# A small vision transformer on eight cores: low parts of weights kept apart on GpSimd and VectorE, and more filler matmuls

## The chip, the cores and the metric

The kernel runs on the eight NeuronCores of one Trainium2 chip. Each core takes one image of a batch of eight through the whole network; nothing is exchanged between cores, and all read the same weights from HBM. The time is device microseconds of the slowest core, from one execution; the time before is the median of three runs. Engines are named as in the profile: PE (TensorE), PEld (its weight loads), DVE (VectorE), ACT (ScalarE), POOL (GpSimd), SP (SyncE, which only issues DMA here).

## The reference

All in float32, one image per core, S = 66 tokens (2 class tokens, 64 patches) of D = 192.

```python
h = concat(cls_tok, cls_embedding, patches @ W + b + pos)          # 66 x 192
h = h + complex_attention(layernorm(h))     # "encoder": 12 heads, scores = |complex product|, softmax, context
x = layernorm(h)
for i in range(4):
    nx = rmsnorm(x, ln1[i]);  q, k, v = nx @ attn_q[i], nx @ attn_k[i], nx @ attn_v[i]     # 192 -> 768, 12 heads of 64
    x = x + softmax(q @ k.T + rel_bias) @ v @ attn_o[i]
    nx = rmsnorm(x, ln2[i])
    y = relu(nx @ ffn_wi[i]) @ ffn_wo[i]                           # 192 -> 768 -> 192
    if i in (1, 3):                                                # 8 experts, top 2 of softmaxed gate logits
        y = y + sum(cw[:, e] * (gelu(nx @ w1[e]) @ w2[e]) for e in range(8))
    x = x + y
return h + rmsnorm(x, ln_f)
```

## The kernel before

Every engine has one hand-written instruction stream; semaphores alone order them. Each engine works in order, so an instruction that waits holds all that is written behind it.

**Weights.** Matmuls run in a single-pass float32 form, so a weight is used as two parts: high (rounded) and low (weight minus high), and a product is x_hi·w_hi + x_hi·w_lo + x_lo·w_hi. All weights but the output projections ("o") are 52 blocks of 128 x 1152, numbered in the order of use: layer 0 has blocks 0 to 4 (qk0, qk1, v, w1, w2), layer 1 blocks 5 to 25 (qk0, qk1, v, then w1 and w2 of the dense block and eight experts), layer 2 blocks 26 to 30, layer 3 blocks 31 to 51. SP loads block m into raw slot m % 8 and waits for the low part of block m - 8 before (line 311), in order, with the "o" matrices in the same queue. ACT copies the high part into split slot m % 10 (`high_parts`, L744, which the profile shows as L723). The low part (`low_parts`, L269) is a subtraction of two SBUF tensors, done by DVE for even m and by POOL for odd m. Each engine's stream says where its parts stand: `low_parts(engine, wait_on, parity, at, upto)` does those below `upto`. In a layer `first` is the number of its block qk0 plus 10: 10, 15, 36 and 41.

**Stages.** First the patch embedding, a layer norm, the encoder (products, sums of squares L955, square root, subtraction of the maximum L964, exponential, transposes, context), a second layer norm (L887), then four layers. A layer transposes the normalised rows (`x_transposes`), makes q and k in two halves (`rows_main`, `rows_rest`; ACT scales the keys, DVE the queries; PE transposes both and ACT copies them back), takes row maxima on DVE (L991), exponentials on ACT, transposes them, makes the context and the output projection, and adds the residual on DVE (L1006). Then the second norm and either a dense block (`dense_rows_out`, layers 0 and 2) or a dense block and eight experts (layers 1 and 3; `turn` transposes hidden rows, `down` multiplies them with w2). In an expert layer DVE takes the two largest gate logits (`two_largest`, a 66x1 subtraction L905), ACT an exponential, DVE the experts' weights cw (`expert_weights`, L917). The root of each norm is POOL's (L336, L337), and ACT and DVE wait for it (rstd_ready).

**Fillers.** `warmth(n, where)` issues n matmuls of 128x512 zeros in bf16 (L398) into a bank that nobody reads.

**Where the low parts stand before.** POOL: blocks 1 and 3 around the second layer norm, then after each root of a layer. DVE: blocks 0 (and nothing else) in the encoder; in a layer after `x_tail` (up to first - 7), after the queries (first - 5), after the context (first - 3), after the second `x_tail` and before the wait for the root (first - 1), between the halves of `hidT_lo` in a dense block (first + 1), after each expert.

Of the kernel before, what the change touches and what calls it, by code (L numbers as in the profile page):

```python
# [98 lines left out]
def vit_tower(nc, weights, patches, tok_w, rows, wcomplex, buckets, features, out):  # L99
    with ExitStack() as ctx:  # L100
# [112 lines left out]
        hid_d_ready, hTd_ready, diff_ready, lg_read = (sem(n) for n in ("hid_d_ready", "hTd_ready", "diff_ready", "lg_read"))  # L213
# [43 lines left out]

        def low_done(m):

            return lo_ready[m % 2], m // 2 + 1  # L260

        def low_parts(engine, wait_on, parity, at, upto):

            upto = min(upto, len(SPLITS))
            for m in range(at, upto):
                if m % 2 == parity:
# [61 lines left out]
        def _(pool):  # L328
# [34 lines left out]
            done(nc.gpsimd.tensor_copy(bias_split[:, 0], bias[:, :]))  # L363
            nc.gpsimd.tensor_tensor(bias_split[:, 1], bias[:, :], bias_split[:, 0].bitcast(F32), ALU.subtract).then_inc(bias_ready, 1)
            split_at = low_parts(nc.gpsimd, pool, 1, 0, 2)
# [3 lines left out]
            split_at = low_parts(nc.gpsimd, pool, 1, split_at, 4)  # L369
            for layer in range(LAYERS):  # L370
                for which in (1, 2):
# [4 lines left out]
                    split_at = low_parts(nc.gpsimd, pool, 1, split_at, first - 2 if which == 1 else first + 1)  # L376
# [7 lines left out]
        def _(pe):  # L384
# [24 lines left out]
            def rows_rest(k, banks, parts, fulls, between=None):  # L409
# [8 lines left out]
                if between:  # L418
                    between()
                pe.wait_ge(xd_ready, 2 * k + 1)  # L420
                for b in range(2):
                    mm(outs[b], xT_lo[:, 0, :], hi[:, b * HALF:(b + 1) * HALF], False, False)
                for b in range(2):
                    mm(outs[b], xT_lo[halves[b], 1, :], hi[halves[b], F:F + HALF], False, True).then_inc(fulls[b], 1)
# [97 lines left out]
            warmth(8, big[3])  # L522
            for g in range(2):

                pe.wait_ge(exp_ready, g + 1)
                probs_T(g)
            for g in range(2):
# [7 lines left out]
            for layer in range(LAYERS):  # L535
                k = ln_no(layer, 1)
                if layer == 0:
                    pe.wait_ge(bias_ready, 1)
# [70 lines left out]
                warmth(8 if layer == 0 else 1, big[0])  # L609
# [33 lines left out]
                def dense_rows_out():  # L643
# [3 lines left out]

                    pe.wait_ge(hid_a_ready, hid_a_count(layer, 0))
                    tiles_T(tp[0], hid[n % 2], firsts).then_inc(hT_full, 1)
                    warmth(1, sc[0])  # L650
# [68 lines left out]
        def _(act):  # L719
# [69 lines left out]
            for layer in range(LAYERS):  # L789
# [4 lines left out]
                split_at = high_parts(split_at, first - 2)  # L794
# [48 lines left out]
        def _(dve):  # L843
# [65 lines left out]
            def expert_weights(i):  # L909
# [7 lines left out]
                done(nc.vector.tensor_tensor(cw[:, :], cw1[:, :], cw2[:, :], ALU.add))  # L917
# [43 lines left out]
            for g in range(2):  # L961

                dve.wait_ge(root_ready, 2 * (g + 1))
                nc.vector.tensor_tensor(prob[:, g], prob[:, g], bcast(mx[:, g], S), ALU.subtract).then_inc(sub_ready, 1)  # L964
            for g in range(2):
                done(inverse_sums(g, g + 1))
# [10 lines left out]
            for layer in range(LAYERS):  # L977
                k = ln_no(layer, 1)
                first = split_no("qk0", layer) + SPLIT_SLOTS
                x_tail(k)  # L980
                split_at = low_parts(nc.vector, dve, 0, split_at, first - 7)

# [164 lines left out]
```

## Time and profile before

| | |
|---|---|
| median of 3 runs | 230.8 us (230.06 to 233.85) |
| the profiled execution | 231.03 us; span of its slowest core 229.5 us |
| spans of the eight cores | 221.0 to 229.5 us |
| granted PE clock, mean of each core | 0.885 to 0.940 |
| busy on core 1 | PE 197.3 us (86%), DVE 134.9 (59%), ACT 116.7 (51%), POOL 93.1 (41%) |
| DMA | 35.38 MB, mean 154 GB/s |

A span goes from the first to the last instruction of a core; the time is a little longer. PE's granted clock is 1.00 or 0.50 of 2.4 GHz. An engine's idle time costs something only where the chain that ended last goes through what it waits for.

### The profile page before, as it was taken

The numbers are of one execution on the slowest core, as the hardware profiler recorded it, in microseconds if no ns is written. First come the engines' busy times: TensorE is split into PE (matmuls) and PEld (weight loads), VectorE is DVE, ScalarE is ACT, GpSimd is POOL, SyncE is SP. The second block draws the span as 40 slices with busy tenths as digits, with TensorE's granted clock in tenths as the row PEclk, the third lists the DMA queues.
The fourth block names the chain that finished last, engine by engine and source line by source line (L and its number), as shares of the span: only waits on it lengthen the run. The fifth ranks groups of instructions, "written<-read, shape, count | busy, mean of one in ns | idle before, by whom it ended". The sixth has DMA issues, their size and how long they took to land.

```text
span 229.5 us, 4660 instructions; the slowest of 8 cores (221.0 to 229.5 us)
## 1 busy us (share of the span) xinstructions
PE 197.3 (86%) x1480; PEld 125.0 (54%) x1480; DVE 134.9 (59%) x264; ACT 116.7 (51%) x191; POOL 93.1 (41%) x73
## 2 busy tenths in 40 slices
PE   6779077998989899789999969799898995999991
PEld 2325062465555665347767935474655552776790
DVE  0135926446652614888999863644725578987452
ACT  0068285136627553298864643753256719983300
POOL 4103605750345004739653824005350291999001
PEclk9999755599999958958999988958999998899998
DMA  5958994236573200508589992616641051830000
GB/s 141 273 204 186 289 329 164 60 145 208 186 226 116 93 3 10 197 9 302 190 262 337 317 348 98 208 16 202 204 151 47 3 157 53 261 150 3 0 3 12
DMA packets 9837, 35.38 MB, mean 154 GB/s; under 512 B 1957, under 2 KB 2195, under 8 KB 9813
## 3 DMA queue, kind: packets, MB, share of 16 engines
q1 hardware_dynamic: 9813, 35.07, 48.1%
q8 instruction: 13, 0.21, 0.4%
q14 instruction: 11, 0.09, 0.1%
HBM read 35.01 MB, written 0.06 MB: 153 GB/s over the span
## 4 chain that ended last, share of the span: by engine, by line
PE 65%; DVE 12%; issue 9%; ACT 5%; DMA 4%; POOL 2%; SPq 1%; POOLq 0%; DVEq 0%; ACTq 0%
PE big L386 44%; PE sc L386 12%; PE tp L464 5%; DMA raw<-weights 4%; DVE gsc L905 3%; DVE split L269 2%; DVE mag L955 2%; POOL rstd L336 1%; PE tp L469 1%; DVE shift L991 1%; DVE h_pad L887 1%; ACT hid L828 1%; ACT v_tok L726 1%; PE tp L386 1%; DVE h_pad L928 1%
## 5 line engine op out<-in xcount | busy, mean ns | idle before, releaser
L269 POOL TENSOR_TENSOR split<-raw,split 128x1152 fp32r<-128x1152 f32 x20 | 56.6, 2832 | 19.5 <-ACT split L723 19.3
L723 ACT ACTIVATE split<-raw 128x1152 fp32r<-128x1152 f32 x40 | 44.7, 1156 | 3.0 <-DMA raw<-weights 3.0
L336 POOL TENSOR_SCALAR rstd<-ms 66x1 f32<-66x1 f32 x9 | 6.8, 753 | 82.6 <-ACT sq L753 82.6
L269 DVE TENSOR_TENSOR split<-raw,split 128x1152 fp32r<-128x1152 f32 x20 | 38.9, 1944 | 1.6 <-DVE h_pad L928 1.0
L386 PE MATMUL big<-split,xT_hi 128*66 128x384 f32 (+1 forms) x192 | 38.2, 374 | 0.1
L386 PE MATMUL big<-split,hidT_hi 128*66 128x192 f32 x240 | 27.4, 265 | 0.9 <-ACT hidT_hi L723 0.7
L386 PEld LDWEIGHTS big<-split,hidT_hi 128*66 128x66 f32 x240 | 23.2, 146 | 5.0 <-issue 5.0
L386 PEld LDWEIGHTS big<-split,xT_hi 128*66 128x66 f32 (+1 forms) x192 | 17.4, 144 | 13.0 <-issue 10.7
L386 PE MATMUL big<-split,xT_lo 128*66 128x384 f32 (+1 forms) x96 | 23.1, 389 | 0.0
L386 PE MATMUL big<-warm 128*128 128x512 bf16 x45 | 16.0, 491 | 3.0 <-POOL warm L339 1.7
L269 POOL TENSOR_TENSOR split<-wc_sb,split 128x1152 fp32r<-128x1152 f32 x6 | 17.0, 2839 | 1.6 <-ACT split L723 1.6
L828 ACT ACTIVATE hid<-big,rstd 66x384 f32<-66x384 f32 x20 | 10.6, 572 | 12.1 <-PE big L386 6.1
L386 PEld LDWEIGHTS big<-split,xT_lo 128*66 128x66 f32 (+1 forms) x96 | 8.6, 139 | 14.9 <-issue 14.9
L464 PE MATMUL tp<-ident,hid 66*128 66x66 f32 x120 | 11.9, 232 | 5.2 <-ACT hid L828 5.0
L1030 DVE CAST hidT_hi<-tp 128x198 fp32r<-128x198 f32 x36 | 11.4, 356 | 8.3 <-PE tp L464 7.6
L986 DVE TENSOR_SCALAR q_tok<-big,rstd 66x384 f32<-66x384 f32 x8 | 4.9, 614 | 18.2 <-PE big L386 18.2
L386 PE MATMUL big<-split,hidT_lo 128*66 128x192 f32 x120 | 14.4, 253 | 0.4 <-DVE hidT_lo L894 0.4
L726 ACT ACTIVATE xT_hi<-tp,feat_sb 128x66 fp32r<-128x66 f32 x8 | 2.5, 317 | 22.1 <-PE tp L457 15.2
L464 PEld LDWEIGHTS tp<-ident,hid 66*128 66x128 f32 x120 | 10.1, 146 | 6.7 <-issue 6.6
L894 DVE TENSOR_TENSOR hidT_lo<-tp,hidT_hi 128x198 fp32r<-128x198 f32 x40 | 12.7, 354 | 0.9 <-ACT hidT_hi L723 0.9
L386 PE MATMUL big<-o_raw,ctxT 128*66 128x192 f32 x48 | 12.5, 430 | 0.0
L386 PE MATMUL sc<-split,xT_hi 128*66 128x384 f32 (+1 forms) x64 | 12.3, 383 | 0.0
(157 smaller groups left out, 299.8 us busy)
## 6 DMA issues: line engine op xcount, KB each, us to landing
raw<-weights SPq DMA_DIRECT2D x40, 576.0 KB, 5.2
tokw<-weights SPq DMA_DIRECT2D x6, 576.0 KB, 4.9
wc_sb<-weights SPq DMA_DIRECT2D x6, 576.0 KB, 5.9
o_raw<-weights SPq DMA_DIRECT2D x4, 576.0 KB, 8.8
wc_sb<-wcomplex SPq DMA_DIRECT2D x1, 768.0 KB, 7.3
tokw<-tok_w SPq DMA_DIRECT2D x2, 288.0 KB, 4.7
bias<-bias_rows SPq DMA_DIRECT2D x1, 204.2 KB
patch_sb<-patches SPq DMA_DIRECT2D x1, 198.0 KB, 2.9
```

What stands on the lines that cost most here:

```text
L269: engine.tensor_tensor(w[:, 1, :], raw[m % RAW_SLOTS][:, 0:SLOT], w[:, 0, :].bitcast(F32), ALU.subtract).then_inc(lo_ready[parity], 1)
L336: done(nc.gpsimd.tensor_scalar(dst, src, eps, None, ALU.add))
L386: return nc.tensor.matmul(out_ap, lhsT, rhs, start=first, stop=last, **kw)
L464: last = nc.tensor.transpose(bank_ap[:, n * S:(n + 1) * S], src[:, j * 128:(j + 1) * 128], ident[0:S, 0:S])
L723: return nc.scalar.activation(dst, src, ACT.Copy)
L726: return nc.scalar.activation(dst, src, ACT.Identity, scale=scalar)
L828: nc.scalar.activation(hid[n % 2][:, b * HALF:(b + 1) * HALF], hid_banks(e)[b][0:S, 0:HALF], ACT.Gelu if e else ACT.Relu, scale=rstd[:, k: ...
L894: return nc.vector.tensor_tensor(dst, whole, hi.bitcast(F32), ALU.subtract)
L905: nc.vector.tensor_tensor(gsc[:, 0:1], top[:, 1:2], top[:, 0:1], ALU.subtract).then_inc(diff_ready, 1)
L955: ins = nc.vector.tensor_tensor(mag[:, g // 2, g % 2 * CT:(g % 2 + 1) * CT, :], c[:, :, 0:S], c[:, :, S:2 * S], ALU.add)
L986: nc.vector.tensor_scalar(tok["q"][:, half * HALF:(half + 1) * HALF], big[2 * half][0:S, 0:HALF], rstd[:, k:k + 1], None, ALU.mult).then_i ...
L1030: nc.vector.tensor_copy(hi[:, part_of[part], :], tiles(tp[part])).then_inc(hTd_ready, 1)
```

## The change

1. `low_by(m)` replaces m % 2: block 1 goes to DVE (with block 0), the rest as before.
2. POOL does the low part of the attention bias only after the encoder's transposed probabilities were copied (pT_ready 2), and no block before the second layer norm; in a layer it goes up to first - 1 after the first root. After the second root it does none in dense layers, and in expert layers waits for a new semaphore, cw_ready, which the last instruction of `expert_weights` raises.
3. DVE does block 2 after the encoder's subtractions, none between the queries and the row maxima, and the part up to first - 1 after the wait for the root (expert layers) or after its half of the dense hidden rows (dense layers).
4. ACT does high parts up to first - 1, was first - 2, before the keys.
5. PE: in `rows_rest` the two long low products come before `between()`; fillers are spread over the encoder's waits, the norm of layer 0, the layer changes (4 after an expert layer, 2 after a dense one, was 1) and the dense blocks.

```diff
+        def low_by(m):
+            return m % 2 if m > 1 else 0
         def low_done(m):
-            return lo_ready[m % 2], m // 2 + 1
+            return lo_ready[low_by(m)], sum(low_by(n) == low_by(m) for n in range(m + 1))
...
             done(nc.gpsimd.tensor_copy(bias_split[:, 0], bias[:, :]))
+            pool.wait_ge(pT_ready, 2)
             nc.gpsimd.tensor_tensor(bias_split[:, 1], bias[:, :], bias_split[:, 0].bitcast(F32), ALU.subtract).then_inc(bias_ready, 1)
-            split_at = low_parts(nc.gpsimd, pool, 1, 0, 2)
             pool.wait_ge(cvar_ready, 2)
             inverse_root(rstd_ln[:, 1:2], mv[:, 1, 1:2], EPS_LN).then_inc(rstd_ready, 1)
-            split_at = low_parts(nc.gpsimd, pool, 1, split_at, 4)
+            split_at = 0
...
-                    split_at = low_parts(nc.gpsimd, pool, 1, split_at, first - 2 if which == 1 else first + 1)
+                    if which == 1:
+                        split_at = low_parts(nc.gpsimd, pool, 1, split_at, first - 1)
+                    elif layer in MOE_LAYERS:
+                        pool.wait_ge(cw_ready, MOE_LAYERS.index(layer) + 1)
+                        split_at = low_parts(nc.gpsimd, pool, 1, split_at, first + 1)
...
-                if between:
-                    between()
                 pe.wait_ge(xd_ready, 2 * k + 1)
                 for b in range(2):
                     mm(outs[b], xT_lo[:, 0, :], hi[:, b * HALF:(b + 1) * HALF], False, False)
+                if between:
+                    between()
...
             pe.wait_ge(v_ready, 1)
-            warmth(8, big[3])
+            warmth(4, big[3])
+            pe.wait_ge(csq_ready, 4)
+            warmth(3, big[3])
+            pe.wait_ge(mag_ready, 2)
+            warmth(2, big[3])
+            pe.wait_ge(root_ready, 4)
+            warmth(2, big[3])
+            pe.wait_ge(sub_ready, 2)
+            warmth(4, big[3])
             for g in range(2):
                 pe.wait_ge(exp_ready, g + 1)
                 probs_T(g)
+            warmth(2, big[3])
...
                 if layer == 0:
+                    warmth(2, big[0])
                     pe.wait_ge(bias_ready, 1)
...
                 bias_in(0)
-                warmth(8 if layer == 0 else 1, big[0])
+                if layer == 0:
+                    warmth(2, big[0])
+                    pe.wait_ge(cvar_ready, 2)
+                    warmth(2, big[0])
+                    pe.wait_ge(rstd_ready, 2)
+                    warmth(2, big[0])
+                else:
+                    warmth(4 if layer - 1 in MOE_LAYERS else 2, big[0])
                 x_transposes(k, h_pad)
...
+                    warmth(2, sc[0])
                     pe.wait_ge(hid_a_ready, hid_a_count(layer, 0))
                     tiles_T(tp[0], hid[n % 2], firsts).then_inc(hT_full, 1)
-                    warmth(1, sc[0])
+                    warmth(2, sc[0])
...
                 x_main(k)
                 mean_square(k)
-                split_at = high_parts(split_at, first - 2)
+                split_at = high_parts(split_at, first - 1)
...
-                done(nc.vector.tensor_tensor(cw[:, :], cw1[:, :], cw2[:, :], ALU.add))
+                nc.vector.tensor_tensor(cw[:, :], cw1[:, :], cw2[:, :], ALU.add).then_inc(cw_ready, 1)
+                dve.wait_ge(cw_ready, i + 1)
...
                 nc.vector.tensor_tensor(prob[:, g], prob[:, g], bcast(mx[:, g], S), ALU.subtract).then_inc(sub_ready, 1)
+            split_at = low_parts(nc.vector, dve, 0, split_at, 3)
...
                 x_tail(k)
+                dve.wait_ge(rstd_ready, k + 2)
                 split_at = low_parts(nc.vector, dve, 0, split_at, first - 7)
-                dve.wait_ge(rstd_ready, k + 2)
...
-                split_at = low_parts(nc.vector, dve, 0, split_at, first - 5)
                 for half in range(2):
                     dve.wait_ge(s_full, 4 + 2 * layer + half + 1)
...
                 k = ln_no(layer, 2)
                 x_tail(k)
-                split_at = low_parts(nc.vector, dve, 0, split_at, first - 1)
                 dve.wait_ge(rstd_ready, k + 2)
+                if layer in MOE_LAYERS:
+                    split_at = low_parts(nc.vector, dve, 0, split_at, first - 1)
...
                         nc.vector.tensor_scalar(hid[n % 2][:, HALF:F], hid_banks(0)[1][0:S, 0:HALF], rstd[:, k:k + 1], 0.0,
                                                 ALU.mult, ALU.max).then_inc(hid_d_ready, 1)
+                        split_at = low_parts(nc.vector, dve, 0, split_at, first - 1)
```

## Rows read from the trace of the kernel before

**Rows 1.** The chain that ended last by engine (the page's part 4).

```profile
PE 65%; DVE 12%; issue 9%; ACT 5%; DMA 4%; POOL 2%; SPq 1%; POOLq 0%; DVEq 0%; ACTq 0%
```

**Rows 2.** Spans and granted clocks of two cores (the view of cores).

```profile
core 1: 229.5 us, clock 0.892
...
core 2: 221.0 us, clock 0.940
```

**Rows 3.** Core 1 by stretch: us, PE, PEld, DVE, ACT, POOL, PEclk, DMA, GB/s.

```profile
26.50:46.90 20.40, 14.85 (x70) 8.94 (x70) 10.13 (x20) 10.47 (x16) 8.25 (x8) 0.50 0.63 208
...
81.00:87.80 6.80, 6.80 (x33) 4.38 (x34) 1.21 (x4) 2.54 (x4) 0.00 (x0) 0.50 0.01 2
...
105.00:135.00 30.00, 27.85 (x260) 21.48 (x258) 27.27 (x45) 17.88 (x22) 18.52 (x7) 1.00 0.86 290
...
193.60:197.00 3.40, 3.40 (x18) 2.09 (x15) 3.40 (x6) 3.40 (x5) 2.56 (x1) 0.51 0.43 104
```

**Rows 4.** Timeline, layers 0 and 1: start, us, engine, line, [idle <-releaser].

```profile
47.02 0.35 PE L464 MATMUL tp<-ident,k_tok 66*128 66x66 f32 x3
...
51.30 0.36 PE L386 MATMUL sc<-shift,minus_r 66*66 66x198 f32 x2 [0.46 <-DVE shift L991]
...
56.04 0.57 PE L386 MATMUL big<-probT,v_tok 66*64 66x66 f32 x12
...
57.43 1.35 DVE L269 TENSOR_TENSOR split<-tokw,split 128x1152 fp32r<-128x1152 f32 x1
...
59.15 0.48 DVE L1006 TENSOR_TENSOR h_pad<-big,h_pad 66x128 f32<-66x128 f32 x2 [0.38 <-PE big L386]
...
60.75 1.43 POOL L336 TENSOR_SCALAR rstd<-ms 66x1 f32<-66x1 f32 x1 [11.87 <-ACT sq L753]
...
65.29 1.77 DVE L269 TENSOR_TENSOR split<-raw,split 128x1152 fp32r<-128x1152 f32 x1
...
69.37 2.21 ACT L723 ACTIVATE split<-raw 128x1152 fp32r<-128x1152 f32 x2
...
71.59 0.58 ACT L726 ACTIVATE k_tok<-big,rstd 66x384 f32<-66x384 f32 x1
```

**Rows 5.** Timeline of layer 1, context to the expert after the router.

```profile
80.95 0.92 PE L386 MATMUL big<-probT,v_tok 66*64 66x66 f32 x12
...
86.67 0.48 DVE L1006 TENSOR_TENSOR h_pad<-big,h_pad 66x128 f32<-66x128 f32 x2 [3.61 <-PE big L386]
...
98.58 1.03 PE L464 MATMUL tp<-ident,hid 66*128 66x66 f32 x6 [2.28 <-ACT hid L828]
```

**Rows 6.** Lines by form: count, busy us, mean ns, then idle time before them.

```profile
L269 POOL TENSOR_TENSOR split<-raw,split 128x1152 fp32r<-128x1152 f32 x20 | 56.6, 2832 | 19.5 <-ACT split L723 19.3
...
L905 DVE TENSOR_TENSOR gsc<-top 66x1 f32<-66x1 f32 x2 | 6.8, 3410 | 0.6 <-DVE top L904 0.5
```

**Rows 7.** Timeline of both layer norms and the encoder's softmax.

```profile
11.61 0.60 DVE L887 TENSOR_SCALAR x_pad<-h_pad,mv,rstd_ln 66x128 f32<-66x128 f32 x2 [0.99 <-POOL rstd_ln L337]
...
21.43 0.75 DVE L955 TENSOR_TENSOR mag<-csq 66x198 f32<-66x198 f32 x2 [1.95 <-ACT csq L772]
...
21.82 2.12 POOL L364 TENSOR_TENSOR bias_split<-bias,bias_split 66x792 fp32r<-66x792 f32 x1
...
22.76 4.24 DVE L955 TENSOR_TENSOR mag<-csq 66x198 f32<-66x198 f32 x2
...
30.19 1.50 PE L469 MATMUL tp<-ident,prob 66*66 66x66 f32 x12 [7.33 <-ACT prob L783]
...
37.90 2.81 DVE L887 TENSOR_SCALAR h_pad<-h,mv,rstd_ln 66x128 f32<-66x128 f32 x2 [1.19 <-POOL rstd_ln L337]
```

**Rows 8.** Core 1 by stretch: the encoder's end and late layer 1.

```profile
36.00:37.00 1.00, 1.00 (x4) 0.39 (x3) 0.53 (x2) 1.00 (x2) 0.13 (x1) 0.50 0.75 280
...
37.00:38.00 1.00, 1.00 (x4) 0.35 (x3) 0.10 (x1) 0.55 (x1) 0.85 (x3) 0.50 0.18 74
...
122.00:136.00 14.00, 11.84 (x115) 9.69 (x114) 12.40 (x24) 5.66 (x10) 5.72 (x3) 0.99 1.00 338
```

More of the change, by code:

```diff
@@ L212, in vit_tower @@
                              "ctxd_ready"))
-        hid_d_ready, hTd_ready, diff_ready, lg_read = (sem(n) for n in ("hid_d_ready", "hTd_ready", "diff_ready", "lg_read"))
+        hid_d_ready, hTd_ready, diff_ready, lg_read, cw_ready = (sem(n) for n in ("hid_d_ready", "hTd_ready", "diff_ready", "lg_read", "cw_ready"))
         def ffn_no(layer, e):
@@ L265, in low_parts @@
             for m in range(at, upto):
-                if m % 2 == parity:
+                if low_by(m) == parity:
                     wait_on.wait_ge(hi_ready, m + 1)
```

## The prediction

> **What bounds the kernel now.** I read the chain of work that ended last, then the cores' spans and clocks, then core 1's stretches, and then the timeline wherever the chain leaves TensorE. Core 1 is the slowest core, and its trace is the profiled one. The chain is 65% TensorE, and 12% and 9% of it are VectorE and "issue", that is, time spent behind something else [rows 1]. The spans differ by 8.5 us between cores 1 and 2, which run the same program; the faster one had the higher mean clock [rows 2]. So two things cost time: stalls on the chain, and stretches in which TensorE was granted its lower level.
>
> Core 1 shows the lower level (0.50, that is 1.2 of 2.4 GHz) in six stretches: from 26.5 to 46.9, 81.0 to 87.8, 98.0 to 105.0, 135.6 to 139.0, 149.3 to 156.1 and 193.6 to 197.0 (the rows of the third to fifth repeat the pattern); the long expert stretch from 105 to 135 ran at 1.00 [rows 3]. What such a stretch costs is read from one piece of work at both levels: from the context products to the residual addition layer 0 takes 59.15 - 56.04 = 3.1 us at full clock, layer 1 takes 86.67 - 80.95 = 5.7 us at the lower one [rows 4, 5]. That is 2.6 us for a stretch of 6.8, or **0.38 us lost per us** at the lower level.
>
> **The stalls.** Two low parts may lie in one another's way: GpSimd's take 2.6 us or more, 2.83 in the mean [rows 6]. In the encoder VectorE's two sums of squares take 4.24 us in a row behind GpSimd's bias_split part at 21.82 and its low part behind that; the ones before took 0.75 for both. TensorE idles 7.33 us before the transposes at 30.19, and in that gap the low level begins. The two h_pad instructions of the second norm take 2.81, where the same two of the first norm took 0.60 [rows 7]. In both expert layers the 66x1 subtraction of the router takes 3.41 us [rows 6], and TensorE idles 2.28 us for the gelu behind it [rows 5].
>
> **The change part by part.** Blocks are numbered as in the front part.
>
> *Encoder and norm of layer 0.* Block 1 goes to VectorE behind block 0 (1.35 each, the kind's price in [rows 4]), in the 1.95 us that VectorE waited for ACT's squares before 21.43 [rows 7]: free. Block 2's part follows the subtractions, in the 1.5 us that the exponential's table load and first half leave: free. Without these gaps each would cost its 1.35. bias_split's part (2.12) moves behind pT_ready, to about 28, done before layer 0 asks for it. Removed: 4.24 - 0.70 = 3.5 and 2.81 - 0.60 = 2.2 us [rows 7]. With the fillers (15 of them between the scores and the softmax) the 20.4 us stretch at the lower level could go too: 20.4 x 0.38 = 7.8. Together 13.5 us, which would bring layer 0's first key transposes from 47.02 [rows 4] to 33.5.
>
> But something else is late next. ACT's high parts before the keys now go up to first - 1, so ACT must copy block 8 before it scales the keys of layer 0. Block 8 was issued at about 21.4, last but one of a line of loads that kept DMA full: share 0.75 in 36 to 37, 0.18 in 37 to 38 [rows 8]. A block of 590 KB at the 338 GB/s of [rows 8] is 1.7 us, so block 8 is there between 36 and 37.5; I take 37. Then 1.1 for the high part, 0.6 for the keys, 0.1 for the way: transposes at 38.8. So the gain here is **8.2 us**, not 13.5, and hardly depends on the encoder's clock: with the low level kept it is 3.5 + 2.2 = 5.7.
>
> *High parts in the other layers.* Before, ACT did two (2.21 for both) and went on to the keys at 71.59 without idling [rows 4]. Now layers 1, 2 and 3 do three: keys 1.1 later, of which TensorE, which transposes the queries first, waits about 0.75. Between 0 (if the products are slow) and 1.1 each; **+0.75 x 3 = 2.25 us lost**.
>
> *Low parts on VectorE.* Block 4's part (and 30's in layer 2) no longer sits before the row maxima: TensorE's wait of 0.46 for them goes [rows 4], **-0.5 x 2**. But now two parts follow the context where one stood: 57.43 to 58.78, and the residual addition began at 59.15. Two end at 60.1: **+1.0 x 2** at full clock, nothing at the lower one, where the products end later. In the dense blocks block 8 (34) moves behind hid, so that VectorE does two parts around its first hidT_lo where it did one (1.77 us, with GpSimd in the way [rows 4]). GpSimd is idle there now, so each takes 1.35: the second hidT_lo comes 0.3 later in layer 0, 0.7 in layer 2, where the two new fillers also stand where TensorE hardly waited. With the filler at the way into the next layer: **+1.3**.
>
> *Router.* GpSimd waits for cw_ready, so the subtraction falls to some 0.15 us. The gelu then starts 3 us earlier, and TensorE, which waited 2.28 for it [rows 5], meets it done: **-2.28 and about the same in layer 3**, -4.5. Queued behind the wait on GpSimd are block 15 (41) and the later ones; TensorE reads block 15 some 8 us after cw is known. From then on GpSimd (2.65) and VectorE (1.35) together need 4.0 us per expert, and an expert lasts a little over 4 (the 30 us of [rows 3] hold seven of them): tight, but enough. SP's load of block 23 goes out behind block 15, some 5 us later against TensorE than before, and is needed some 15 us after. If GpSimd wins the port at cw_ready, VectorE's block 14 waits for one GpSimd part (2.65) or, as the subtraction does now (3.41 against 2.83 in the mean, so more than one [rows 6]), for two; TensorE then waits about 1.2 or 3.9 per expert layer. I take nothing and keep 2.4 and 7.8 for the rivals. The Trainium skill, SBUF — State Buffer, section "SBUF: two separate sides", has the port pair that VectorE and GpSimd share as an exclusive lock, held for one whole instruction by whoever starts first. By that a lost tie costs one part, and the sum would be 2.4 higher at worst. The row of the subtraction speaks for the dearer end.
>
> *Order in rows_rest, fillers at layer changes.* Two products move ahead of a wait: about -0.1 x 4, as ACT sets the next step. Four fillers (about 0.9 us at full clock) before layer 2 lie in TensorE's wait for VectorE; two before layers 1 and 3 add 0.1 each, already in the 1.3.
>
> *Clock behind the encoder.* 98 to 105 and 193.6 to 197 follow the router's stalls, 135.6 the layer change. The stretches at 81 and 149 follow attention, which gets no filler. All five together are 27.4 us [rows 3]: 27.4 x 0.38 = **10.4 us** if none stays.
>
> **The sum.** The profiled execution took 231.0 with a span of 229.5, so 1.5 lie around the span; the median of the three runs is 230.8, nearly the same. 231.0 - 8.2 + 2.25 - 1.0 + 2.0 + 1.3 - 4.5 - 0.4 - 10.4 = 212.0 with full clock everywhere. The time is that of the slowest of eight cores. I let it keep two low stretches in attention as core 1 has now, 2 x 2.6: **217.5 us**.
>
> **The rivals.** (a) *Full clock everywhere*: 212 (211 if block 8 comes by 36). For it: core 2 lost far fewer stretches [rows 2]. Against it: attention idles a little more than before, and eight cores must all be lucky. (b) *The clock keeps falling*: the waits for block 8 and for the later keys leave TensorE with less to do, and three more stretches of 6.8 us appear, in layer 0, a dense block and layer 3: 217.5 + 7.8 = 225. (c) *Late weights in place of the stalls*: DMA is full (share 1.00, 338 GB/s) from 122 to 136 [rows 8]; block 34, issued in it, is now wanted before the keys of layer 2, about 2 us after it comes today, and the expert layer before it gets 5 us shorter. Three us late there gives 220.5; it would have to be 9 late over layers 0 to 3 together to bring 226.5. (d) *The other side*: fillers and fewer stalls make all eight TensorEs denser, and the chip answers with a lower clock. Two expert stretches of 30 us at the lower level are 60 x 0.38 = 23 us: 240. It decides from about 35 us of such stretches on (13.5 / 0.38). Against it: TensorE was busy 27.85 of 30 us from 105 to 135 at 1.00 [rows 3]. The Trainium skill, TensorE: Matmul & The Clock Gate, Part 1, tells of a peak-current limit that sets a die to 13/16 of the clock when three of its cores run dense products. No stretch of this trace that was read shows such a level. (e) *GpSimd wins the port after cw*, so that the change moves the routers' stall instead of ending it: 217.5 + 2.4 = 220 for one part, 225 for two. Against it: when both started at 60.75, VectorE's part ran its 1.35 and GpSimd's small one waited, 1.43 for some 0.2 [rows 4].
>
> **How the numbers follow.** My forecast with its neighbours, 213.5 to 221.5 (with the cheap ends of (c) and (e)), 0.62; (a) 0.13; (b) and the dear end of (e), 221.5 to 226, 0.15; (c) in full, 226 to 231, 0.06; (d) 0.04. Leaving out half of (a) and a little over (c) and (d) gives the range 211.5 to 225. Two per cent, about what a measurement of this kernel can tell from no change, is 226.2: faster 0.89, same 0.07, slower 0.04.
>
> **What would show it.** The four sums of squares near 0.35 to 0.4 us each; the h_pad pair near 0.6; the router's subtraction near 0.15 and no TensorE wait for the gelu behind it. ACT waiting for DMA before a high part in layer 0, its keys near 38 to 39. Three high parts in a row before the keys of layers 1 to 3, and a TensorE wait of 0.7 for them. Two low parts before layer 0's residual addition, which comes late. Low-clock stretches in attention, few elsewhere. The prediction is wrong if the keys of layer 0 come before 36 or after 41, if the clock falls in the expert layers, or if ACT waits for DMA in layers 1 to 3.

## The result, and the profile after

| | kernel before | changed kernel |
|---|---|---|
| median of the runs (range) | 230.8 us (230.06 to 233.85) | 215.25 us (214.84 to 215.7) |
| profiled execution, span of its slowest core | 231.0, 229.5 (core 1) | 215.7, 214.2 (core 2) |
| span of the core with the shortest one | 221.0 (core 2) | 206.1 (core 1) |

The ratio is 0.934, with an interval of 0.928 to 0.940. Here and below a ratio goes by the fast executions alone and a median by all, those included in which a whole die was slower. The forecast was 217.5, in a range from 211.5 to 225. The time lies in the range, 1 per cent under the forecast. This agreement is partly luck, as the stretches show below: two steps missed, one by 6.4 us and one by 4.9 us, in opposite directions.

The chain that ended last in the changed kernel, by engine (it answers to [rows 1]):

```profile
PE 66%; DMA 10%; issue 8%; ACT 6%; DVE 6%; SPq 1%; POOL 1%; POOLq 0%; DVEq 0%; ACTq 0%
```

VectorE's share has halved, from 12% to 6%. DMA has gone from 4% to 10%: some 9 us at the start are in both chains, and what is new is one load of 12.1 us on core 2, the one that ScalarE waits for at 127.28 below. Spans and mean granted clocks of two cores of the changed kernel, which answer to [rows 2]:

```profile
core 1: 206.1 us, clock 0.979
core 2: 214.2 us, clock 0.944
```

Two cores that run one program still lie 8.1 us apart. Core 2 by stretch, with the columns of [rows 3]:

```profile
13.40:27.00 13.60, 12.82 (x49) 4.89 (x49) 4.24 (x7) 6.05 (x10) 0.84 (x1) 0.50 0.76 221
37.30:40.70 3.40, 3.38 (x11) 1.30 (x10) 1.41 (x6) 3.22 (x7) 0.86 (x3) 0.50 0.26 100
91.00:121.00 30.00, 30.00 (x276) 22.85 (x275) 26.85 (x47) 23.29 (x30) 29.86 (x9) 1.00 0.84 260
129.40:136.20 6.80, 6.80 (x51) 4.95 (x52) 1.18 (x2) 2.31 (x4) 0.00 (x0) 0.50 0.02 9
```

The same first stretch on core 1:

```profile
13.40:27.00 13.60, 11.31 (x72) 4.59 (x73) 9.19 (x16) 10.47 (x21) 1.54 (x1) 1.00 0.78 210
```

Of the 20.4 us at the lower level over the encoder's softmax and the norm behind it, 3.4 are left on six cores and none on cores 1 and 3. The two stretches behind the routers have gone on all eight cores. The expert layer ran at 1.00 with TensorE busy throughout. But a stretch has appeared that core 1 of the kernel before did not have: 13.4 to 27.0, in the embedding and the encoder's first products. Four of the eight cores of the changed kernel show it (2, 4, 6, 7), four do not. On core 1, 72 matmuls ran in that stretch; on core 2 it was 49.

Now the timeline of core 2, with the columns of [rows 4]. First the encoder, the norm and layer 0:

```profile
27.67 0.75 DVE L982 TENSOR_TENSOR mag<-csq 66x198 f32<-66x198 f32 x2 [3.23 <-ACT csq L798]
...
29.00 0.62 DVE L982 TENSOR_TENSOR mag<-csq 66x198 f32<-66x198 f32 x2
...
34.49 1.89 POOL L369 TENSOR_TENSOR bias_split<-bias,bias_split 66x792 fp32r<-66x792 f32 x1 [13.44 <-ACT probT L749]
...
36.53 0.56 PE L394 MATMUL sc<-bias_split,flip_r 66*66 66x198 f32 x4 [0.44 <-POOL bias_split L369]
...
38.54 0.60 DVE L913 TENSOR_SCALAR h_pad<-h,mv,rstd_ln 66x128 f32<-66x128 f32 x2 [1.19 <-POOL rstd_ln L341]
...
43.82 0.35 PE L472 MATMUL tp<-ident,k_tok 66*128 66x66 f32 x3
...
54.59 1.35 DVE L273 TENSOR_TENSOR split<-tokw,split 128x1152 fp32r<-128x1152 f32 x1
...
56.28 0.25 PE L465 MATMUL tp<-ident,h_pad 66*128 66x66 f32 x1 [0.70 <-DVE h_pad L1032]
```

The second pair of squares takes 0.62 where it took 4.24, and the h_pad pair 0.60 where it took 2.81 [rows 7]. The second low part ahead of the residual addition costs TensorE 0.70. Then layers 1 and 2:

```profile
70.16 0.37 PE L472 MATMUL tp<-ident,k_tok 66*128 66x66 f32 x3 [0.55 <-ACT k_tok L752]
...
86.80 0.15 DVE L931 TENSOR_TENSOR gsc<-top 66x1 f32<-66x1 f32 x1
...
90.35 0.59 PE L472 MATMUL tp<-ident,hid 66*128 66x66 f32 x6
...
91.11 1.36 DVE L273 TENSOR_TENSOR split<-tokw,split 128x1152 fp32r<-128x1152 f32 x1 [0.17 <-DVE cw L943]
91.14 3.87 POOL L273 TENSOR_TENSOR split<-wc_sb,split 128x1152 fp32r<-128x1152 f32 x1 [7.21 <-DVE cw L943]
...
119.73 1.62 DVE L273 TENSOR_TENSOR split<-raw,split 128x1152 fp32r<-128x1152 f32 x1 [0.53 <-ACT split L749]
120.08 3.76 POOL L273 TENSOR_TENSOR split<-wc_sb,split 128x1152 fp32r<-128x1152 f32 x1
...
122.34 0.25 PE L465 MATMUL tp<-ident,h_pad 66*128 66x66 f32 x1
...
127.28 1.16 ACT L749 ACTIVATE split<-raw 128x1152 fp32r<-128x1152 f32 x1 [1.82 <-DMA raw<-weights]
...
129.05 0.38 PE L472 MATMUL tp<-ident,k_tok 66*128 66x66 f32 x3 [2.47 <-ACT k_tok L752]
```

The router's subtraction takes 0.15 us instead of 3.41 [rows 6], and the transposes behind the gelu, at 90.35, no longer wait. At cw_ready both low parts start within 0.03 us: VectorE's runs its 1.36, and GpSimd's lasts 3.87, the wait included. In layer 2, block 34 is late: ScalarE waits 1.82 us for its load, and TensorE 2.47 for the keys.

In layer 0 it is block 8 that ScalarE waits for, on the four cores without the early stretch. Core 0:

```profile
37.74 1.16 ACT L749 ACTIVATE split<-raw 128x1152 fp32r<-128x1152 f32 x1 [3.12 <-DMA raw<-weights]
...
39.51 0.37 PE L472 MATMUL tp<-ident,k_tok 66*128 66x66 f32 x3 [1.66 <-ACT k_tok L752]
```

Right behind this wait the granted clock of core 0 falls to 0.50, from 41.2 to 54.8, and the attention of layer 0 takes 12.9 us instead of 9.0. So core 0, with a span of 213.6, is nearly as slow as core 2 by another way.

**Where the time went.** Between points that can be read off TensorE's timeline, in us; in brackets the time at the lower level.

| stretch | before, core 1 | after, core 1 | after, core 2 |
|---|---|---|---|
| start to layer 0's key transposes | 47.0 (20.5) | 37.9 (0) | 43.8 (17.1) |
| to its output products | 9.9 | 9.0 | 9.0 |
| to layer 1's key transposes | 15.7 | 17.4 | 17.4 |
| to its output products | 9.9 (1.5) | 9.0 | 9.0 |
| to the first expert's transposes (the router) | 16.1 (5.9) | 11.2 | 11.2 |
| experts, to layer 2's key transposes | 41.8 (9.7) | 36.8 | 38.7 |
| to its output products | 11.3 (2.4) | 10.5 (2.6) | 11.9 (6.8) |
| to layer 3's key transposes | 17.4 (4.5) | 18.8 (4.2) | 17.6 |
| to the first expert's transposes | 22.8 | 20.2 | 20.2 |
| to the end | 37.6 (5.1) | 35.5 (1.9) | 35.4 |

### The profile page after: what moved, and what is told of

Same layout as the page of the kernel before. It is cut to its first block, busy times and chain, and to the rows that moved or that the text cites. A ratio compares the mean times of both kernels' runs of the same rounds, so it can differ in the third digit from the quotient of the medians.

```text
span 214.2 us, 4709 instructions; the slowest of 8 cores (206.1 to 214.2 us)
## 1 busy us (share of the span) xinstructions
PE 194.8 (91%) x1500; PEld 120.9 (56%) x1500; DVE 120.0 (56%) x265; ACT 115.8 (54%) x191; POOL 95.3 (45%) x72
## 4 chain that ended last, share of the span: by engine, by line
PE 66%; DMA 10%; issue 8%; ACT 6%; DVE 6%; SPq 1%; POOL 1%; POOLq 0%; DVEq 0%; ACTq 0%
PE big L394 44%; PE sc L394 14%; DMA raw<-weights 10%; PE tp L472 5%; DVE split L273 3%; ACT split L749 1%; ACT v_tok L752 1%; DVE hidT_lo L920 1%; POOL bias_split L369 1%; ACT probT L749 1%; PE tp L394 1%; ACT k_tok L752 1%; ACT prob L830 1%; ACT csq L798 1%; PE tp L465 0%
## 5 line engine op out<-in xcount | busy, mean ns | idle before, releaser
L273 POOL TENSOR_TENSOR split<-raw,split 128x1152 fp32r<-128x1152 f32 x19 | 61.3, 3250 | 8.0 <-DVE cw L943 7.2
L273 DVE TENSOR_TENSOR split<-raw,split 128x1152 fp32r<-128x1152 f32 x21 | 36.6, 1745 | 2.9 <-POOL rstd L341 1.0
L394 PE MATMUL big<-split,xT_hi 128*66 128x384 f32 (+1 forms) x192 | 36.6, 363 | 0.0
L340 POOL TENSOR_SCALAR rstd<-ms 66x1 f32<-66x1 f32 x9 | 1.9, 216 | 68.4 <-ACT sq L779 68.3
L394 PE MATMUL big<-split,hidT_hi 128*66 128x192 f32 x240 | 26.0, 256 | 0.3
L394 PEld LDWEIGHTS big<-split,hidT_hi 128*66 128x66 f32 x240 | 21.8, 137 | 3.9 <-issue 3.7
L394 PE MATMUL big<-warm 128*128 128x512 bf16 x59 | 20.0, 460 | 4.1 <-POOL warm L343 1.7
L273 POOL TENSOR_TENSOR split<-wc_sb,split 128x1152 fp32r<-128x1152 f32 x6 | 20.5, 3413 | 7.2 <-DVE cw L943 7.2
L1058 DVE CAST hidT_hi<-tp 128x198 fp32r<-128x198 f32 x36 | 11.3, 356 | 6.9 <-PE tp L472 6.9
L394 PEld LDWEIGHTS big<-split,hidT_lo 128*66 128x66 f32 x120 | 11.7, 137 | 1.6 <-issue 1.6
L394 PEld LDWEIGHTS big<-warm 128*128 128x128 bf16 x59 | 5.3, 111 | 11.5 <-issue 10.1
L472 PE MATMUL tp<-ident,hid 66*128 66x66 f32 x120 | 11.2, 227 | 0.0
L394 PE MATMUL sc<-split,xT_hi 128*66 128x384 f32 (+1 forms) x64 | 11.2, 353 | 0.0
```

Of the source, the lines that this page charges most:

```text
L273: engine.tensor_tensor(w[:, 1, :], raw[m % RAW_SLOTS][:, 0:SLOT], w[:, 0, :].bitcast(F32), ALU.subtract).then_inc(lo_ready[parity], 1)
L394: return nc.tensor.matmul(out_ap, lhsT, rhs, start=first, stop=last, **kw)
L472: last = nc.tensor.transpose(bank_ap[:, n * S:(n + 1) * S], src[:, j * 128:(j + 1) * 128], ident[0:S, 0:S])
L1058: nc.vector.tensor_copy(hi[:, part_of[part], :], tiles(tp[part])).then_inc(hTd_ready, 1)
```

## The experiments

Each median stands beside that of the kernel before on the same chip: 232.9 for the first four, 232.8 for the next four, 232.6 for the last three. The changed kernel itself was run again twice: 215.1 (e5) and 214.5 (e11).

**e1: two high parts ahead of layer 2's keys.**

```diff
-                split_at = high_parts(split_at, first - 1)
+                split_at = high_parts(split_at, first - 2 if layer == 2 else first - 1)
```

> The changed kernel with one number put back: in layer 2 alone, ScalarE copies two high parts ahead of the keys (up to first - 2), not three, so that block 34 is copied behind the context. In the changed kernel ScalarE waits 1.82 us there for block 34's load, TensorE then 2.47 us for the keys, and on all eight cores the granted clock falls to its lower level right behind it (3.4 or 6.8 us at 0.50). Theory A, the late block is the cause of both: the wait of TensorE falls to about 0.1 us and the low stretch goes on most cores; -2.4 for the wait and -1.3 to -2.6 for the clock, so 210 to 212 us against 215.25. Theory B, the prediction's own view that the attention of layer 2 falls to the lower level whatever stands before it: the wait goes, the stretch stays, 212.5 to 213.5. Theory C, the block is needed just as early by something else and the wait moves (to the value products or the low part): 215, with a new wait of 2 us in layer 2.

Measured: 214.64 us, ratio to before 0.926 (0.911 to 0.941). No core waits for these keys any more, but the lower level stays in layer 2's attention for 3.4 us on every core. Core 1 of this run, by stretch:

```profile
132.50:135.90 3.40, 3.40 (x23) 2.27 (x19) 2.41 (x5) 2.44 (x3) 0.00 (x0) 0.50 0.00 0
```

So theory B holds for the clock: the wait for these keys is not what drops it. The stretch is shorter without the wait (in the changed kernel it lasted 6.8 us on six of the eight cores). From the first expert's transposes to these keys it takes 36.1 us, 0.7 less than on the quickest cores of the changed kernel. The median does not show the gain apart from the changed kernel's own spread, since in this run the slowest core lost its time in other stretches.

**e2: without the router's wait.**

```diff
-                        pool.wait_ge(cw_ready, MOE_LAYERS.index(layer) + 1)
```

> The changed kernel without GpSimd's wait for cw_ready, so that its low part starts right behind the second norm of layers 1 and 3, as before the change; everything else stays. Theory A, the prediction's: the 66x1 subtraction of the router takes 3.4 us again, TensorE waits about 2.3 us for the gelu in both layers, 4.5 us more, and 1.3 to 2.6 more where the granted clock falls behind the stall: 219.5 to 223 against 215.25. Theory B, the weight path takes it back (GpSimd starts its parts 8 us earlier and the experts then never wait): 216 to 218. If the sum of the router's stall is right but the clock holds, 219.8.

Measured: 218.05 us, 2.8 to 3.5 above the changed kernel. The timeline of core 7, layer 1's router and the change to layer 2:

```profile
83.28 2.64 POOL L273 TENSOR_TENSOR split<-wc_sb,split 128x1152 fp32r<-128x1152 f32 x1
83.34 3.80 DVE L273 TENSOR_TENSOR split<-raw,split 128x1152 fp32r<-128x1152 f32 x1 [1.01 <-POOL rstd L341]
...
119.79 2.65 POOL L273 TENSOR_TENSOR split<-wc_sb,split 128x1152 fp32r<-128x1152 f32 x1 [0.72 <-ACT split L748]
120.23 3.42 DVE L273 TENSOR_TENSOR split<-raw,split 128x1152 fp32r<-128x1152 f32 x1 [0.53 <-DVE h_pad L954]
...
124.64 0.25 PE L464 MATMUL tp<-ident,h_pad 66*128 66x66 f32 x1 [1.64 <-DVE h_pad L954]
```

Neither theory as written. GpSimd now starts 0.06 us ahead, VectorE's part waits it out (3.80 for 1.35 of work), and the router's chain comes late by that alone: TensorE waits 0.59 per router, not 2.3, because GpSimd has one block there and not two in a row. The rest sits where neither theory put it: at the change to layer 2, GpSimd's part again starts first, and TensorE waits 1.64 us for the residual. On seven cores of e2 GpSimd starts first here, and the wait is 0.7 to 1.6; on core 5 VectorE does, and there is none. The kernel before has the same: 1.2 to 2.1 on the four cores where GpSimd's part starts first, 0.2 at most on the others. In the changed kernel VectorE starts first on all eight cores (119.73 against 120.08 above), and the wait is gone.

**e3: without the new fillers, and e4: the fillers alone.** e3 takes back every `warmth` and paced wait of the change; e4 puts them alone into the kernel before. One of the five places, as e4 adds it:

```diff
-            warmth(8, big[3])
+            warmth(4, big[3])
+            pe.wait_ge(csq_ready, 4)
+            warmth(3, big[3])
...
```

> The changed kernel with all filler matmuls and their paced waits as they were before the change (8 behind the scores, 8 before layer 0, 1 at layer changes, 1 in the dense blocks); the low parts, the order and the router's wait stay changed. Theory A, stalls carry most of the gain and the fillers hold the clock in the encoder only: the stretch at the lower level over the softmax of the encoder comes back on most cores, the key transposes of layer 0 come near 40 to 43 us instead of 38.5 on the cores that had no early stretch, and one or two stretches of 3.4 us appear at the layer changes: 218 to 221. Theory B, the fillers carry most of the clock: low stretches in layer 0, in attention of layer 1 and behind the dense block as in the kernel before, 10 us and more in sum: 223 to 227. Theory C, the fillers are worth nothing: 214 to 216, the dense blocks about 0.5 us shorter each.

> The kernel before with the filler matmuls and paced waits of the change alone; all low parts, ScalarE's high parts and the order stay as before. The 4.24 us of the two sums of squares, the 2.81 us of the norm and both router stalls stay. Theory A: the fillers fill the encoder's gaps, so the stretch of 20.4 us at the lower level (7.8 us) shrinks by half or more, but the stalls of the router and what follows stay: 224 to 227 against 230.8. Theory B, fillers without the stalls removed carry most of the gain: 218 to 222. Theory C, they cannot bridge a wait of 4 us and only add their own time: 230 to 232. With the other run (all but the fillers) this shows whether the two halves add up to the 15.5 us.

Measured: 219.25 us without the fillers, ratio 0.941 (0.913 to 0.970); 230.64 with the fillers alone, ratio 0.993 (0.984 to 1.001). Without the fillers every core has the lower level over the encoder's end, as here on core 3, and seven of eight again somewhere between 126 and 152:

```profile
28.00:34.80 6.80, 6.65 (x36) 4.63 (x37) 2.48 (x8) 5.81 (x7) 2.66 (x3) 0.50 0.97 323
```

The time of e3 is theory A's, but not its first step: on the four cores without the early stretch the keys of layer 0 come at 38.6 to 39.0, as in the changed kernel (37.9 to 39.5), and not at 40 to 43. So the encoder's fillers bring these keys no earlier there. On the four cores with the early stretch they come at 44.2 to 45.5, against 42.2 to 43.8 with the fillers.

With the fillers alone, on core 5, the same collision comes back one instruction later:

```profile
24.20 5.32 DVE L982 TENSOR_TENSOR prob<-prob,mx 66x396 f32<-66x396 f32 x2
...
24.47 2.06 POOL L364 TENSOR_TENSOR bias_split<-bias,bias_split 66x792 fp32r<-66x792 f32 x1
...
26.49 2.60 POOL L269 TENSOR_TENSOR split<-raw,split 128x1152 fp32r<-128x1152 f32 x1
...
29.67 1.86 PE L386 MATMUL big<-warm 128*128 128x512 bf16 x4 [4.35 <-DVE prob L982]
```

Whether the two halves add up is open. All but the fillers is worth about 13.6 us (232.9 to 219.25), the fillers alone about 2, which is not clear of nothing, and the fillers on top of the rest about 4. But the two ratios multiplied, 0.941 x 0.993 = 0.934, are the changed kernel's first ratio, and e3's interval is too wide to tell that from its later ones (0.921 in e5, 0.925 in e11). What the trace of e4 does show is that paced fillers wait for the same engine that is stuck (4.35 us here): they fill gaps between steps, not a stall.

**e5 and e11: the changed kernel again**, unaltered, beside the later runs.

> The changed kernel once more, unaltered, as the base for the three runs beside it: 215 us within 1, and on some of the eight cores a stretch at the lower level from about 12 to 27 us (four of eight in its first profile), on others none. If that stretch belongs to fixed cores it is on the same four; if it depends on how the program's gaps fall in time, on others.

Measured: 215.11 us. The early stretch is on cores 2, 3, 4, 6 and 7 this time, in e11 on 2, 6 and 7: it belongs to no fixed core. Counting all profiles of kernels with the unaltered start (nine, the kernel before among them), it is on 36 of 72 cores. In the one profile of the kernel before that stood ahead of the forecast, it was on core 3 alone.

**e6: fillers at the start.**

```diff
                 if k == PATCH_K // 2:
+                    warmth(3, big[0])
                     pe.wait_ge(in_tok[1], 16)
...
+            warmth(5, big[0])
             pe.wait_ge(bias_cols_ready, 1)
...
-            warmth(2, big[0])
+            warmth(6, big[0])
             pe.wait_ge(xa_ready, 1)
```

> The changed kernel with 12 more filler matmuls at the start: 3 ahead of the wait for the second half of the patch weights, 5 ahead of the wait for bias_cols, 4 more ahead of the wait for x0T. In the changed kernel TensorE idles 0.75, 1.24 and 0.78 us there, and on four of eight cores the granted clock is 0.50 from about 13 to 27 us, which puts the key transposes of layer 0 at 42 to 44 us against 38 to 39 on the others. Theory A, those gaps are the cause: no core shows the stretch, the keys come at 37 to 39 us on all eight, and the slowest core gains 2 to 4 us: 211.5 to 213.5 against 215.25. Theory B, the first products themselves are too slow to feed (they wait for loads) and the level falls all the same: 215 to 216, the fillers' own time. Theory C, the keys come early but wait for block 8 until 39 us: the gain is 2 us at most, 213.

Measured: 213.24 us (211.3 to 219.27). No core shows the stretch, nor does any of the 32 cores in this and the three versions below that have these fillers; the keys of layer 0 come on all eight at the time that four cores had before. Core 2, where the changed kernel ran at 0.50:

```profile
13.40:25.00 11.60, 10.60 (x65) 4.26 (x65) 7.19 (x13) 9.00 (x17) 1.32 (x1) 1.00 0.75 208
```

Theory A is shown: with the gaps of 0.75, 1.24 and 0.78 us filled, the level no longer falls. They are a condition and not the whole cause, since half of the cores kept the full clock with them. Theory C's wait is there too: on all eight cores ScalarE still waits 0.5 to 2.1 us for a load just ahead of these keys. The median alone would not have shown it, since one of the four executions took 219 us.

**e7: four alterations together** (the start; two high parts in layers 0 and 2; the second low part moved; the exponential's table loaded early).

```diff
-                split_at = high_parts(split_at, first - 1)
+                split_at = high_parts(split_at, first - 1 if layer in MOE_LAYERS else first - 2)
...
+                if layer - 1 in MOE_LAYERS:
+                    nc.scalar.activation(early[:, :], rstd[:, k:k + 1], ACT.Exp)
...
-                split_at = low_parts(nc.vector, dve, 0, split_at, first - 3)
+                split_at = low_parts(nc.vector, dve, 0, split_at, first - 3 if layer in MOE_LAYERS else first - 5)
```

> The changed kernel with four alterations: the 12 fillers at the start; two high parts, not three, ahead of the keys of layers 0 and 2; the second of VectorE's two low parts in layers 0 and 2 moved from ahead of the residual addition to behind the second norm's rstd, where VectorE waits 2.9 us for the rectified rows; and one 66x1 exponential ahead of the keys of layer 2, so that the 1.28 us table load of the exponential lies there and not in the softmax. Priced from the changed kernel's rows: keys of layer 0 -0.4 to -1.9 where block 8 is late, keys of layer 2 -1.0 to -2.5, residual addition -0.7 twice, table load -0.4; with the fillers' 2 to 4 it makes 5 to 8 us: 207.5 to 211. If the late blocks are only waited for later, or the low stretch in layer 2's attention takes the gain back: 211 to 213.5.

Measured: 212.11 us, ratio to before 0.911 (0.905 to 0.918): the expectation's second range, not its first. From layer 0's output products to layer 1's bias products it takes 11.0 us at full clock, where the changed kernel took 11.8 and the kernel before 10.9: the second low part did cost 0.8. But the table load stood in the way of layer 2's keys (core 6):

```profile
119.42 1.28 ACT L827 ACT_TABLE_LOAD   x1
...
121.53 0.37 PE L473 MATMUL tp<-ident,k_tok 66*128 66x66 f32 x3 [1.00 <-ACT k_tok L755]
```

On all eight cores TensorE waits 1.0 us for these keys, and on core 6 the lower level lasts from 123.4 to 137.0, so that layer 2's attention takes 12.7 us there instead of 9.0.

**e8: the router's wait alone, in the kernel before.**

```diff
+                    if which == 2 and layer in MOE_LAYERS:
+                        pool.wait_ge(cw_ready, MOE_LAYERS.index(layer) + 1)
                     split_at = low_parts(nc.gpsimd, pool, 1, split_at, first - 2 if which == 1 else first + 1)
```

> The kernel before with one part of the change alone: GpSimd waits for cw_ready behind the second norm of layers 1 and 3. All else, the split by odd and even blocks too, is as before. Theory A, the prediction's term: the 66x1 subtraction falls from 3.4 to 0.15 us and TensorE's wait for the gelu (2.3) goes in both layers, 4.5 us, and 1.3 to 3 more where the clock does not fall behind it: 223 to 226.5 against 230.8. Theory B: the wait is worth only what the run without it lost in the changed kernel, 2.8 us: 227 to 228.5. Theory C: with GpSimd later by 8 us in each expert layer, its part for the layer change comes later and TensorE waits there instead: 229 to 231.

Measured: 223.96 us, ratio 0.957 (0.939 to 0.975), so about 9 us from two waits of 2.3. Theory A, and a little above the gain that it priced (4.3 to 7.8). From the output products to the first expert's transposes it takes 11.2 us in both expert layers of core 5, as in the changed kernel, against 13.6 at full clock before. The stretches that followed the stall at 95 to 107 and at 184 to 197 are gone on every core. A wait like theory C's is there too, in another place: late in layer 1 TensorE waits 1.6 to 2.5 us for a gelu on all eight cores. It does not cancel the gain. The subtraction on core 5:

```profile
90.08 0.16 DVE L907 TENSOR_TENSOR gsc<-top 66x1 f32<-66x1 f32 x1 [0.46 <-DVE top L906]
```

**e9 and e10: the table load in an idle stretch, then fillers in attention.** e9 moves the small exponential ahead of `x_main(k)`. e10 adds to e9:

```diff
+                        if half == 0 and x == 1 and layer in MOE_LAYERS:
+                            warmth(2, tp[1])
                         pe.wait_ge(ready, 2 * layer + half + 1)
...
                 exp_transposes(1)
+                warmth(2, sc[0])
                 context(0)
```

> The combined version with its small exponential moved: it stood between ScalarE's high parts and the keys of layer 2, and TensorE still waited 1.00 us for those keys there. Now it stands ahead of xT_hi of layer 2, where ScalarE waited 3.4 us for the transposes in the changed kernel. Theory A: the table load is hidden there and the wait for the keys of layer 2 goes to about 0.1, 0.9 us less: 211 to 211.5 against 212.1 of the combined version. Theory B: the loads set the keys of layer 2 as before and the wait stays: 212 to 212.5.

> The same version with fillers in attention: 2 ahead of each layer's first context product, where TensorE waits 0.34 us for the values, and 2 ahead of the wait for the first keys of layers 1 and 3, where it waits 0.55. In the version without them five of eight cores show the lower level for 3.4 to 6.8 us in the attention of some layer. Theory A, the gaps of attention are the cause and these fillers are enough: two thirds of those stretches go, the slowest core gains 1.3 to 2.6: 209 to 210.5. Theory B, they are too few or stand too late: the same stretches at the same places, 211 to 212 with 0.1 us for each pair of fillers that TensorE would not have waited for.

Measured: e9 211.92 us, ratio 0.901 (0.893 to 0.910); e10 205.70 us, ratio 0.884 (0.877 to 0.891). In e9 the wait for layer 2's keys is gone on all eight cores, as theory A had it. The gain in time is not clear: the ratios of e7 and e9 differ by 0.010, and their intervals overlap. Cores 2 and 7 of the profile still fall towards the end of attention. Core 2 of e9 in layer 1, and core 2 of e10 in the same place:

```profile
74.60:78.00 3.40, 3.40 (x12) 2.52 (x12) 0.36 (x1) 1.16 (x2) 0.00 (x0) 0.50 0.00 0
```

```profile
73.00:79.00 6.00, 5.94 (x35) 3.54 (x34) 2.68 (x7) 3.02 (x6) 0.77 (x2) 1.00 0.00 0
```

In the profile of e10 no core shows the lower level between 40 us and the last two us. The spans of e10:

```profile
core 0: 201.2 us, clock 1.000
...
core 6: 203.4 us, clock 0.990
```

Theory A, and more than it priced (1.3 to 2.6): 2.2 us lie between the quickest and the slowest core, where 8 lay in the changed kernel. Twelve more matmuls (two in each layer, two more in layers 1 and 3) are worth about 4 us over e9 by the ratios, 6 by the medians. This version beats the changed kernel by 9 us.

> The changed kernel once more, as the base beside these two: 215 us within 1, TensorE waiting 0.5 to 2.5 us for the keys of layer 2.

Measured: 214.51 us; the wait for layer 2's keys lies between 0.5 and 1.3 us.

## Why the prediction was right, and where it was not

**Right by mechanism and size.** The encoder's stalls ended as priced (4.24 to 0.62, 2.81 to 0.60); only bias_split's part, priced at nothing, was waited for, 0.44. The routers' stalls too: 2.4 us in each expert layer against 2.3 forecast, and e8 shows that the wait for cw_ready does it. The tie at cw_ready went VectorE's way, as taken: in both expert layers of all eight cores its part starts 0.03 us ahead. So rival (e) didn't happen; e2 has a lost tie behind the norm's root instead, which cost VectorE one GpSimd part, not two, and TensorE 0.59. The Trainium skill, SBUF — State Buffer, section "SBUF: two separate sides", has the port pair that VectorE and GpSimd share held for one whole instruction by whoever starts first; 1.36 beside 3.87, and 2.64 beside 3.80 in e2, agree with it. For the 66-row operations the price was higher than one part: two of them took 5.32 us in e4, past two GpSimd parts, and all 16 router subtractions of the kernel before (two on each core) lasted past two. The third high part costs 0.55 in layer 1 and 0.70 in layer 3 (0.75 forecast), the second low part 0.8 (1.0 forecast). Block 8 sets layer 0's keys on the cores that reach them early, at 37.9 to 39.5 (38.8 forecast). Rival (d) is excluded: 91 to 121 ran at 1.00.

**Wrong: the gain at layer 0's keys "hardly depends on the encoder's clock".** On four cores they came at 42.2 to 43.8, because the clock fell before the encoder, between 11.6 and 13.4 us. The forecast went by core 1, which did not fall there; core 3 of the same trace did, from 11.4 to 28.5. The gain is then 3 to 5 us, not 8.2. e6 shows the condition, the gaps at the start. For the encoder's end the sentence holds: in e3 6.8 us at the lower level there left the keys at 38.6 to 39.0. Of the forecast's three signs of being wrong two came: keys after 41, and ScalarE waiting for DMA in layers 1 to 3 (1.82 us for block 34). The second told nothing, since core 1 of the kernel before already had such a wait, 3.0 us at 125.66. The third, a falling clock in the expert layers, did not come in the experts; on cores 0, 3 and 5 the level was lower for 3.4 us around layer 1's output products (between 74.7 and 82.1).

**Wrong: the sum at full clock, 212.** Add each stretch of the table from a core that shows no lower level in it (9.6 for layer 2's attention, from e3): 37.9 + 9.0 + 17.4 + 9.0 + 11.2 + 36.8 + 9.6 + 17.6 + 20.2 + 35.4 = 204.1, and 1.5 around it: 205.6. So 6.4 us of gain were missed. One term had been left out altogether: the end of TensorE's wait of 2.1 us at the change from layer 1 to layer 2. VectorE starting first ends it (e2 brings 0.7 to 1.6 of it back on seven cores), and the added fillers stand in what is left (e3, with one filler there, waits 0.5 to 0.8). Another was mis-sized, the 0.38 us lost per us at the lower level: it divides 2.6 us by the whole stretch of 6.8, but the two points that it compares lie only 5.7 us apart. By the same rows it is 2.6 / 5.7 = 0.46. The router has (16.1 - 11.2 - 2.4) / 5.9 = 0.42, and the last stretch (37.6 - 36.2) / 3.4 = 0.41, with the 36.2 of e8 and without the last 1.7 us, where the level costs nothing (35.4 to 35.5 in the changed kernel with 0 to 1.9 us of it). At 0.42 the 27.4 us are 11.5, 1.1 more than forecast. The rest is spread over the other stretches, none above 1 us.

**Wrong the other way: what the slowest core loses.** The forecast gave it two attention stretches, 5.2 us. Core 2 lost 214.2 - 204.1 = 10.1: 5.9 to the early stretch (43.8 - 37.9), 1.9 to block 34, 2.3 to layer 2's attention. Rival (c) thus happened in small on one core: 1.82 us late where it took 3. Rival (b) happened in part, on core 0, which kept the lower level for 13.6 us in layer 0 behind the wait for block 8. Added up, the forecast's terms give 212.0 + 5.2 = 217.2, where it wrote 217.5. With both misses put in it is 217.2 - 6.4 + 4.9 = 215.7, the profiled execution; that is bookkeeping, as both misses are read from that execution.

**What is left open.** Why one execution's core falls at the start and another's does not was not settled; the gaps are the condition, but the same gaps left half of the cores at full clock.

## What to carry to other kernels

Read the granted clock of every core, not of the slowest alone: a stretch at the lower level that one core of eight shows will be on another core next time, and the slowest of eight pays for it. When two engines want one resource, what decides is who starts first, so the same wait can end one stall and turn another round far away; look up every place where the two meet. Do not expect fillers to bridge a stall: alone they gained nothing clear of noise and left 4.35 us of idle time standing. With the stalls gone, filling the last gaps, together with three small moves, brought 9 us.

## What was not expected of the hardware

Little was needed to keep the clock where products are small: with two fillers in front of a wait of 0.34 us in each layer, and two more in front of 0.55 in two of them, no core of e10's profile shows the lower level between 40 us and the last two, where four of e9's do. Both low parts share one resource by whole instructions: in the experts most of GpSimd's take 3.76 to 3.87 us and VectorE's up to 2.8, for work of 2.65 and 1.35, yet TensorE never waits for them from 91 to 121 us. A load of ScalarE's exponential table took 1.28 us and cost nothing once it stood in an idle stretch, but 1.0 us of TensorE's time where it stood ahead of the keys (e7 against e9).
